# A two-pass group-norm and 1x1-convolution kernel: ScalarE takes mean and squares of one chunk in turn, roots move into the second pass, six chunks are kept and the ring has six slots

## The diff under test

`KEPT` becomes 6 and the first pass's ring 6 slots; the loop's turn is 12 chunks instead of 14, and the kept squares come in 8 pieces of 3072 columns, all in the loop. ScalarE takes `close(g)` and then `squares(g)`. Between the passes ScalarE makes variance plus eps (an Identity activation) and not the root; VectorE finds the largest square by a reciprocal of the variance. The root is taken for tile 0 alone (one column) before the second pass; for the other 120 columns it follows on ScalarE after the third chunk of tile 0 and on VectorE after the fourth, and the picking matmul with them. The first half stores are issued one activation later. The quantisation step's refinement is written with one reciprocal less in its chain.

```diff
-KEPT = 5
-RING1 = 7
+KEPT = 6
+RING1 = 6
-TURN = 2 * RING1
-PRE = 8
+TURN = 12
+PRE = 12
+PIECE = 3072
+FIRST_PIECES = []
...
-            def roots(n, first, cols):
+            def variances(n, first, cols):
                 act.wait_ge(var_made, n)
-                nc.scalar.activation(std[:, first:first + cols], var_ps[:, first:first + cols], ACT.Sqrt,
-                                     scale=-1.0, bias=eps[:, :]).then_inc(std_guess, 1)
+                nc.scalar.activation(var_eps[:, first:first + cols], var_ps[:, first:first + cols], ACT.Identity,
+                                     scale=-1.0, bias=eps[:, :]).then_inc(var_kept, 1)
...
-            close(0, 0)
             for g in range(PRE):
-                close(g + 1, 0)
+                close(g, 0)
                 squares(g, 0)
...
                 for g in range(PRE, PRE + TURN):
-                    close(g + 1, t)
+                    close(g, t)
                     squares(g, t)
...
-            for g in range(PRE, PRE + TURN - 2):
-                close(g + 1, TURNS - 1)
+            for g in range(PRE, PRE + TURN - 1):
+                close(g, TURNS - 1)
                 squares(g, TURNS - 1)
-                if g == PRE + 4:
-                    roots(1, 0, SOON)
-            squares(PRE + TURN - 2, TURNS - 1)
+                if g == PRE + 3:
+                    variances(1, 0, SOON)
+                    act.wait_ge(var_kept, 1)
+                    nc.scalar.activation(std[:, 0:1], var_eps[:, 0:1], ACT.Sqrt).then_inc(std_guess, 1)
             close(PRE + TURN - 1, TURNS - 1)
             squares_of_last()
-            roots(2, SOON, TURN)
+            variances(2, SOON, TURN)
...
-            store_half(0, 0)
             for c in range(1, TC):
...
-                    act.wait_ge(multiplied, EXTRA + (2 * c + h - 1))
+                    act.wait_ge(multiplied, 2 if c == 1 and h == 0 else EXTRA + (2 * c + h - 1))
...
-                    if c == 1:
-                        store_half(h, 1 - h)
-                    elif c == 2 and h == 0:
-                        store_half(1, 1)
-                if c > 2:
+                    if c <= HALVED:
+                        store_half(c - 1, h)
+                if c > HALVED:
                     store(0, c - 1)
+                if c == 2:
+                    act.wait_ge(var_kept, 2)
+                    nc.scalar.activation(std[:, 1:N1 + 1], var_eps[:, 1:N1 + 1], ACT.Sqrt).then_inc(std_guess, 1)
...
+            def largest_of(n, first, cols):
+                at = slice(first, first + cols)
+                dve.wait_ge(var_kept, n)
+                then(nc.vector.reciprocal(recip_var[:, at], var_eps[:, at]))
+                then(nc.vector.tensor_tensor(square_maxs[:, at], square_maxs[:, at], recip_var[:, at], ALU.mult))
+                then(nc.vector.tensor_reduce(largest_so_far[:, n - 1:n], square_maxs[:, at], AX_X, ALU.max))
+            def reciprocal_roots(n, first, cols):
+                at = slice(first, first + cols)
                 dve.wait_ge(std_guess, n)
...
             for g in range(PRE, PRE + TURN - 1):
                 maxima(g, TURNS - 1)
...
-                elif g == PRE + 6:
-                    statistics(1, 0, SOON)
-                    largest_of(0, 0, SOON)
+                if g == PRE + 3:
+                    largest_of(1, 0, SOON)
+                    reciprocal_roots(1, 0, 1)
...
-            statistics(2, SOON, TURN)
-            largest_of(1, SOON, TURN)
+            largest_of(2, SOON, TURN)
...
             def affine_of_rest():
+                reciprocal_roots(2, 1, N1)
+                dve.wait_ge(picked, 1)
+                for i in range(2):
...
+                    then(nc.vector.tensor_tensor(by_row[:, i, :, :], at, own, ALU.mult))
...
+                        if isinstance(t, int) and t == 0 and c == 4 and h == 0:
+                            pe.wait_ge(combined, u)
+                            pe.wait_ge(stats_ready, 2)
+                            pe.matmul(picked_ps, pick[:, :], group_stats[:, :, 1:N1 + 1],
+                                      start=True, stop=True).then_inc(picked, 1)
```

More of the change, by code:

```diff
@@ L60, in preact_quant_conv_kernel @@
     assert GC == 4 and BLOCK1 == 32 and BLOCK2 == 4 and OWN == GC * BLOCK2
-    assert PRE + TURNS * TURN == N1 and TURNS * KEPT_PART == KEPT * COLS and KEPT_PART % BANK == 0
+    assert PRE + TURNS * TURN == N1 and KEPT_PARTS * PIECE == KEPT * COLS and len(FIRST_PIECES) + TURNS - 1 == KEPT_PARTS
     assert TC < EARLY <= 2 * TC and TC == RING2 and REST <= RING1
@@ L78, in preact_quant_conv_kernel @@
         halves = ring[:, :, :].rearrange("p s (h f) -> p (s h) f", h=2)
-        kept_parts = ring[:, RING1:SLOTS, :].rearrange("p s f -> p (s f)").rearrange("p (t e) -> p t e", e=KEPT_PART)
+        kept_parts = ring[:, RING1:SLOTS, :].rearrange("p s f -> p (s f)").rearrange("p (t e) -> p t e", e=PIECE)
         levels = sb("levels", [P, 2, HALF], I16)
@@ L88, in preact_quant_conv_kernel @@
         first_sum = sb("first_sum", [P, 1])
-        first_sq_sums = sb("first_sq_sums", [P, REST + TURNS])
-        first_sq_maxs = sb("first_sq_maxs", [P, REST + TURNS])
+        first_sq_sums = sb("first_sq_sums", [P, REST + KEPT_PARTS])
+        first_sq_maxs = sb("first_sq_maxs", [P, REST + KEPT_PARTS])
+        var_eps = sb("var_eps", [P, N1 + 1])
+        recip_var = sb("recip_var", [P, N1 + 1])
         tail_sum = sb("tail_sum", [P, 1])
@@ L130, in preact_quant_conv_kernel @@
         parity = small(2)
[L131 to L134, removed]
         product = ctx.enter_context(nc.psum_tensor("product", [P, 2, HALF], F32))
@@ L141, in preact_quant_conv_kernel @@
         pair_junk = product[:, 1, :]
-        kept_squares = product[:, :, :].rearrange("p h f -> p (h f)")[:, 2 * HALF - KEPT_PART:2 * HALF]
+        kept_squares = product[:, :, :].rearrange("p h f -> p (h f)")[:, 2 * HALF - PIECE:2 * HALF]
         var_ps = banks[:, 2, 0:N1 + 1]
-        picked_ps = banks[:, 3, 0:2 * (N1 + 1)]
+        picked_ps = product[:, 1, 0:2 * N1]
         row_ps = banks[:, 0, 0:P]
@@ L335, in squares_of_kept @@
             def squares_of_kept(j):
+                if not (isinstance(j, int) and j == 0):
+                    act.wait_ge(kept_maxed, j)
                 nc.scalar.activation(kept_squares, kept_parts[:, bass.ds(j, 1), :], ACT.Square,
@@ L466, in _ @@
                                     ALU.mult).then_inc(w_tern_ready, 1)
+            then(nc.vector.tensor_scalar(w_small[:, 4:5], w_small[:, 1:2], 0.5 / QMAX, None, ALU.mult))
             dve.wait_ge(w_transposed, 1)
@@ L495, in maxima_of_kept @@
                 dve.wait_ge(kept_squared, j + 1)
[L496 to L502, removed]
+                nc.vector.tensor_reduce(first_sq_maxs[:, bass.ds(j + REST, 1)], kept_squares, AX_X,
+                                        ALU.max).then_inc(kept_maxed, 1)
+            double_rstd = group_stats[:, 1, :]
@@ L504, in statistics @@
                 dve.wait_ge(std_guess, n)
[L505 to L509, removed]
@@ L510, in statistics @@
-                nc.vector.tensor_tensor(rstd_square[:, at], half_rstd[:, at], half_rstd[:, at],
-                                        ALU.mult).then_inc(stats_ready, 1)
+                then(nc.vector.reciprocal(var_eps[:, at], std[:, at]))
+                then(nc.vector.tensor_tensor(double_rstd[:, at], std[:, at], recip_var[:, at], ALU.mult))
+                nc.vector.tensor_tensor(double_rstd[:, at], double_rstd[:, at], var_eps[:, at],
+                                        ALU.add).then_inc(stats_ready, 1)
@@ L512, in statistics @@
                 dve.wait_ge(stats_ready, n)
[L514 to L517, removed]
             for i in range(REST):
@@ L658, in _ @@
             pe.matmul(var_ps[:, N1:N1 + 1], neg_mean1[:, :], tail_sum[:, :], start=False, stop=True).then_inc(var_made, 1)
-            pe.wait_ge(stats_ready, 2)
-            pe.matmul(picked_ps, pick[:, :], group_stats[:, :, :].rearrange("p s n -> p (s n)"),
-                      start=True, stop=True).then_inc(picked, 1)
             pe.wait_ge(rows_maxed, 1)
```

59 lines of the change are left out of this document (28 added, 31 removed).

## The program it belongs to

```python
def _act_quant(x):
    xc = jnp.clip(x, -8.0, 8.0)
    s = jnp.maximum(jnp.max(jnp.abs(xc)), EPS) / QMAX          # over the whole tensor
    return jnp.clip(jnp.round(xc / s), -QMAX, QMAX) * s
def _weight_quant(w):
    s = jnp.maximum(jnp.mean(jnp.abs(w), axis=(1, 2, 3), keepdims=True), EPS)
    return jnp.clip(jnp.round(w / s), -1.0, 1.0) * s
def _gn(v, G=32, eps=1e-5):
    g = v.reshape(B_, G, C_ // G, H_, W_)
    return ((g - mean(g)) / jnp.sqrt(var(g) + eps)).reshape(v.shape)
# out = x + conv1x1(_act_quant(_gn(x)), _weight_quant(w))
```

## Where the time went without the edit

| | |
|---|---|
| median of the runs | 1868.37 us |
| the profiled execution | 1868.27 us, span 1866.5 us |
| DMA | 795 MB, mean 426 GB/s |
| busy share | VectorE 72%, ScalarE 58%, TensorE 57%, GpSimd 24% |
| loads | 251 of 2048 KB |
| stores | 126 of 2048 KB, 4 of 1024 KB |

### One profiled run, no edit

The page is one execution under the profiler, slowest core; times in us unless marked ns, Lnnn a source line. Parts: engine busy times, 40 slices in busy tenths (PEclk is TensorE's granted clock), DMA queues, the critical chain, the costliest instruction groups (busy, mean ns, idle before and its releaser), DMA issues.

```text
span 1866.5 us, 10231 instructions
## 1 busy us (share of the span) xinstructions
PE 1061.7 (57%) x2239; PEld 313.8 (17%) x2239; DVE 1336.5 (72%) x711; ACT 1086.7 (58%) x797; POOL 451.9 (24%) x380
## 2 busy tenths in 40 slices
PE   0999999999999646533333433334333433344332
PEld 0333333333333211100000000000000000000000
DVE  4999999999999979846555665566555665566553
ACT  0999999999999757634444444434443444434441
POOL 0777777777777400000000000000000000000000
PEclk9999999999999855555555555555555555555555
DMA  9999999999999999999999999999999999999998
GB/s 407 429 427 428 428 429 429 428 428 428 429 428 428 428 351 429 430 431 431 431 431 431 432 431 431 430 432 431 431 431 431 431 431 431 430 432 431 431 431 368
DMA packets 55035, 795.00 MB, mean 426 GB/s; under 512 B 6256, under 2 KB 6256, under 8 KB 6256
## 3 DMA queue, kind: packets, MB, share of 16 engines
q1 hardware_dynamic: 36144, 526.40, 66.3%
q10 hardware_dynamic: 18880, 268.48, 33.6%
HBM read 526.42 MB, written 268.44 MB: 426 GB/s over the span
## 4 chain that ended last, share of the span: by engine, by line
DMA 65%; DVE 16%; ACT 6%; issue 4%; POOL 2%; another core or an unknown queue 2%; PE 2%; SPq 0%; ACTq 0%; DVEq 0%; POOLq 0%
DMA out_dram<-ring 36%; DMA ring<-in_x_dram 29%; DVE square_maxs L486 7%; DVE ring L594 6%; ACT ring L319 3%; POOL levels L295 2%; ACT levels L422 2%; PE product L637 1%; DVE levels L588 1%; DVE first_sq_maxs L496 1%; ACT levels L401 0%; ACT product L312 0%; PE product L633 0%; ACT product L336 0%
## 5 line engine op out<-in xcount | busy, mean ns | idle before, releaser
L674 PE MATMUL product<-levels,w_lhsT 128*128 128x512 bf16 x1024 | 483.3, 627 | 705.6 <-DVE levels L588 705.6
L422 ACT ACTIVATE levels<-ring,tile_affine 128x2048 int16<-128x2048 f32 x240 | 490.8, 2090 | 582.7 <-DMA ring<-in_x_dram 568.5
L594 DVE SCALAR_TENSOR_TENSOR ring<-product,out_scale,ring 128x2048 f32<-128x2048 f32 (+1 forms) x258 | 600.8, 2329 | 0.1
L486 DVE TENSOR_REDUCE square_maxs<-ring 128x4096 f32 (+1 forms) x119 | 522.8, 4416 | 34.7 <-ACT ring L319 34.6
L588 DVE TENSOR_SCALAR levels<-levels 128x2048 bf16<-128x2048 int16 (+1 forms) x258 | 176.6, 684 | 445.0 <-ACT levels L422 434.3
L295 POOL TENSOR_TENSOR levels<-ring 128x512 f32<-128x512 f32 x360 | 449.5, 1278 | 182.2 <-DMA ring<-in_x_dram 179.7
L319 ACT ACTIVATE ring<-ring,group_stats 128x4096 f32<-128x4096 f32 x119 | 440.4, 3701 | 0.0
L637 PE MATMUL product<-levels,neg_mean 128*128 128x512 f32 x720 | 364.8, 617 | 12.6
L674 PEld LDWEIGHTS product<-levels,w_lhsT 128*128 128x128 bf16 x1024 | 110.2, 130 | 1078.2 <-DVE levels L588 823.5
L633 PE MATMUL product<-ring,neg_mean 128*128 128x512 f32 x480 | 236.5, 615 | 3.1 <-DMA ring<-in_x_dram 2.1
L637 PEld LDWEIGHTS product<-levels,neg_mean 128*128 128x128 f32 x720 | 118.4, 189 | 240.2 <-POOL levels L295 206.8
(11 more groups left out here) (82 smaller groups left out, 56.2 us busy)
## 6 DMA issues: line engine op xcount, KB each, us to landing
ring<-in_x_dram SPq DMA_DIRECT2D x251, 2048.0 KB, 15.2
out_dram<-ring ACTq DMA_DIRECT2D x126, 2048.0 KB, 44.7
out_dram<-ring ACTq DMA_DIRECT2D x4, 1024.0 KB, 5.6
levels<-in_L_conv_weight_dram ACTq DMA_DIRECT2D x2, 16.0 KB, 8.4
```

Of the source, the lines that this page charges most:

```text
L422: nc.scalar.activation(levels[:, h, :], halves[:, 2 * s + h, :], ACT.Identity, bias=tile_affine[:, a, 1, :], scale=tile_affine[:, a, 0, :] ...
L486: nc.vector.tensor_reduce(square_maxs[:, bass.ds(k + 1, 1)], ring[:, slot1(REST + g), :], AX_X, ALU.max).then_inc(maxed, 1)
L594: nc.vector.scalar_tensor_tensor(part, product[:, h, at], out_scale[:, :], part, ALU.mult, ALU.add).then_inc(combined, 1)
L674: mm = pe.matmul(product[:, h, n * BANK:(n + 1) * BANK], w_lhsT[:, :], ints[:, h, n * BANK:(n + 1) * BANK], start=True, stop=True)
```

## Timing with the edit

Faster: a run takes 0.57% less time than it did.

The changed kernel takes 1857.86 us (median of 5 runs, 1856.52 to 1859.82); the ratio to the time before is 0.9943, with a 95% interval of 0.993 to 0.9955. The forecast was 1856.0 in a range of 1853.5 to 1862. The profiled execution took 1858.08 us for a span of 1856.3.

A forecast was written before the change was run, and what follows sets the result against it. The kernel was taken to be bound by the bytes the DMA moves, except in a gap between the passes. 1868.27 - 4.89 (one load) - 8.5 (gap) + 1.0 = 1855.9, said as 1856 us; range 1853.5 to 1862.

The forecast's parts named there:

- likeliest case: Whole kernel: a time of 1853.5 to 1858.5 us, the forecast itself; chance 0.74.
- Pass one keeps its length: First pass: ScalarE, VectorE and ring fit within the 4.89 us between landings, so the edits cost nothing there.
- The new wait: ScalarE, first pass: squares wait for the mean just taken, adding 0.15 us a chunk, at most 0.30.
- Smaller ring and shorter use cancel: First pass's ring: six slots leave 15.1 us between issue and landing, as seven did; 12.2 behind a piece.
- The turn: Between the passes: final product at 645.9 us instead of 653.7, first half store at 655.6 instead of 662.6.
- The early statistics: VectorE, eight chunks before pass one's end: about 3 us, made good at 0.55 us per chunk.
- The gap, 8.5 to 1.0: DMA between the passes: the 8.5 us lost in the 45 us there shrink to 1.0.
- Deferred work hidden: Second pass, near 676 us: the postponed root and statistics take 5.5 us, costed at nothing behind the DMA's queue.
- One load less, 4.89: Second pass: 122 loads instead of 123 save 4.89 us wherever the DMA is never idle.
- Drain unchanged: End of the kernel: the drain of stores takes as long as before.
- Rival 1: Between the passes: the gap closes only in part, four half stores expose 5.8 us, total 1860.8; chance 0.16.

The follow-up runs named there:

- the kernel with the old order: The changed kernel, but ScalarE again takes the next chunk's mean ahead of this chunk's squares in pass one; 1873.8 us, ratio 1.0031.
- three chunks stored by halves: The changed kernel with the third chunk's store by halves too (`HALVED = 3` for 2); 1856.44 us, ratio 0.9934.
- everything but the store order: The changed kernel, but the first four half stores stand where they stood before, each ahead of the next activation; 1863.92 us, ratio 0.9977.

## Afterwards

### Why the prediction was right

The forecast was 1.9 us low, which is within the 3.3 us that the five runs span, with its likeliest case the one that happened. Point by point:

- *Pass one keeps its length.* Right: its last load lands at 631.5 us (631.1 before). The new wait was mis-sized: 4.52 us from mean to mean when ScalarE runs end to end (499.97 to 504.49) against 4.29 in the kernel with the old order, so 0.23 us a chunk instead of 0.15; the bounds, 0 and 0.30, held it. With 4.52 a turn of 12 is 57.1 of 58.7 us.
- *Smaller ring and shorter use cancel.* Right: 14.8 and 12.2 us measured, 15.1 and 12.2 forecast; the kernel with the old order shows that the smaller ring can't do without the shorter use.
- *The turn.* Last squares 641.4 (641.1 forecast), final product 646.55 (645.9), first quarter 649.36 (648.8), half stores 655.2, 658.5, 661.7, 664.6 (655.6, 658.2, 661.1, 664.0). Two pieces were wrong, and by luck they nearly cancel. The early statistics took 4.6 us, not 3, and VectorE never made it good, since its seven maxima stand end to end until 641.1; it cost 0.6 us. The forecast shared out before's time by steps, but three steps that read two tiles each (L513, L521, L522) took 1.34, 0.62 and 1.19 us there, the last two on a single column, and each ended within 0.13 us of the end of a piece of GpSimd's fold (608.2, 609.5, 610.7); with GpSimd idle the step that took 0.62 takes 0.28 on 120 columns. Before's L507 and L508, 1.21 and 1.24 us, end in the same way with a piece. So such steps seem to wait for GpSimd; no run took GpSimd away to show it. The other piece: the first half was stored 5.8 us after the first quarter's start, as before, and not 6.8, since the activation put ahead of the store held it up by nothing: it ran from 653.90 to 655.98, and the store was issued at 655.17, as soon as its sum was there (655.14); that gave 1.0 us back.
- *The gap, 8.5 to 1.0.* Measured 1.5. The causes were named right, but not weighed against each other: the runs give the larger share to the stores' order and little to the deferral.
- *Deferred work hidden.* Right: on VectorE it lies at 675.9 to 680.3, 4.4 us; the kernel without it takes the same time.
- *One load less, 4.89.* Right as a term (250 loads in the profile, 251 before), and the 1.4 us that a shorter queue costs stand in the gap's 1.5.
- *Drain unchanged.* In the two profiled executions this step missed by 1.6 us. The sum with the measured gap, 4.89 + 8.5 - 1.5, gives 11.9 us, which the median DMA engine gained; the time ends with the last of the 16 engines, 7.7 us behind the median instead of 6.1. In the kernels of the experiments, whose last store is issued alike, that distance is 4.9 to 9.5 us, so it isn't shown that the change made it longer.
- *Rival 1* asked for 4.8 us more at the turn, and 0.5 came. The Trainium skill's fixed part of about 2.0 us for each DMA ("DMA: Bandwidth & Descriptors", section on the anatomy of one DMA, which is about DMAs that GpSimd issues, while ScalarE issues these stores) would have given 8 for four halves, an estimate. The trace doesn't agree: 0.5 us came, and the halves were never alone in flight, which may be why.

### What to carry to other kernels

When a transfer-bound kernel has one weak stretch, look at when the *second and third* transfer that should fill it are issued, not at the first alone: an engine that issues a store only after waiting for its sum delays all that stand behind it. A change in the order of an engine's program can free a buffer, which is worth something even where the engine itself has time to spare; and a buffer moved from a ring to keeping data can pay less than its transfer, because the ring is also the queue that bridges the next gap (here 2.7 of 4.9 us for the sixth, and a loss for the seventh). Cost a pieced-in job by its worst moment (the load behind it), not by its mean.

### What the runs showed of the hardware

The 16 DMA engines don't stay together. In the changed kernel's profiled execution the last one falls behind in the second pass, from 1.1 us behind the median in the store that lands near 700 us to 8.7 near 1800, and finishes the last store 7.7 us after the median one, which is 0.4% of the time and larger than most parts of this change; the profiled executions of the experiments show 5 to 11 us there. The longest of these among whole last stores, 9.5 us, is in an execution that took 3.6 us more than the next of its kernel (three chunks stored by halves), and the shortest, 4.9, in the shortest of eleven (everything but the store order), so the lag may be much of what executions of one kernel differ by.

In the kernel with the old order, loads of 2 MB issued 10.2 us ahead of their landing kept the DMA full; behind most pieces it was 7.7 to 8.8 us, and there it wasn't full.

In the changed kernel three VectorE steps that read two tiles and started while GpSimd folded ended with a piece of the fold, 0.62 to 1.34 us long on one column or 109; with GpSimd idle one of them took 0.28 us on 120 columns.
